# Edge layer of a graph network: the layer norm of a group two chunks later, and the collecting of a chunk behind the next spread

### Which function is being tuned?

```python
def _L2_gnn_ref(h, e, src, dst, W1, b1, W2, b2):
    x = jnp.concatenate([h[src], h[dst], e], axis=1)
    m = jax.nn.relu(x @ W1 + b1) @ W2 + b2
    h_new = jax.ops.segment_sum(m, dst, num_segments=h.shape[0])
    return h_new
...
x = _layernorm(x + _L0_gnn_ref(x, src, dst, ...))
x = _layernorm(x + _L1_gnn_ref(x, edge_weight, src, dst))
x = _layernorm(x + _L2_gnn_ref(x, edge_weight1, src, dst, ...))
x = _layernorm(x + _L3_gnn_ref(x, edge_index, ...))
```

### What does the change do?

DVE runs the layer norm of a finished group in the group's following chunk `k == 3` instead of `k == 1`; the two first sorting steps move one chunk earlier (chunks 1 and 2 instead of 2 and 3), so that chunk 3 is free of sorting. ACT's square root for the norm moves with it. On PE, `collect` of a chunk moves from the end of that chunk to the next one, behind the spread there; the turning and product of the node sums stay in the chunks 0 and 1. The loops run two turns longer. The branches for another split of the blocks (`PEG == 1`) are dropped.

```diff
-    SORT_AT = {2: {2: ("runs", 0), 3: ("ranks", 0), 4: ("half0", 0), 5: ("half1", 0), 6: ("runs", 1), 7: ("ranks", 1),
-                   8: ("half0", 1), 0: ("half1", -1)},
-               1: {4: ("runs", 0), 5: ("ranks", 0), 6: ("half0", 0), 8: ("half1", 0)}}[PEG]
-    KEYS_AT = {2: {6: 0, 1: -1}, 1: {10: 0}}[PEG]
-    FIRST = {2: -7, 1: -8}[PEG]
+    SORT_AT = {1: ("runs", 0), 2: ("ranks", 0), 4: ("half0", 0), 5: ("half1", 0), 6: ("runs", 1), 7: ("ranks", 1),
+               8: ("half0", 1), 0: ("half1", -1)}
+    KEYS_AT = {6: 0, 1: -1}
+    NORM_STEP = 3
+    FIRST = 1 - CPG
...
-                for c in range(FIRST, NCH + 2):
+                for c in range(FIRST, NCH + NORM_STEP + 1):
                     k, g = c % CPG, c // CPG
...
-                    if g >= 1 and k == 1:
+                    if g >= 1 and k == NORM_STEP:
                         root(L2, g - 1)
...
-                for c in range(FIRST, NCH + 2):
+                for c in range(FIRST, NCH + NORM_STEP + 1):
                     k, g = c % CPG, c // CPG
                     units = len(SUBS[c]) if 0 <= c < NCH else 0
                     if units:
                         unit(c, 0)
                     if 0 <= c + 2 < NCH:
                         spread(c + 2)
+                    if 0 <= c - 1 < NCH:
+                        collect(c - 1)
                     for n in range(1, units):
                         unit(c, n)
                     for n in range(units):
                         collect_unit(c, n)
                     sort(c)
-                    if 0 <= c < NCH:
-                        collect(c)
                     if g >= 1 and k < 2:
                         node_steps(L2, g - 1, "linear")[k]()
...
-                for c in range(FIRST, NCH + 2):
+                for c in range(FIRST, NCH + NORM_STEP + 1):
...
                     if g >= 1 and k == 0:
                         sums_to_cat(g - 1)
-                    if g >= 1 and k == 1:
+                    if g >= 1 and k == NORM_STEP:
                         finish(L2, g - 1, "linear")
```

More of the change, by code:

```diff
@@ L112, in build_program @@
     SUB = 6
-    SORT_AT = {2: {2: ("runs", 0), 3: ("ranks", 0), 4: ("half0", 0), 5: ("half1", 0), 6: ("runs", 1), 7: ("ranks", 1),
-                   8: ("half0", 1), 0: ("half1", -1)},
-               1: {4: ("runs", 0), 5: ("ranks", 0), 6: ("half0", 0), 8: ("half1", 0)}}[PEG]
-    KEYS_AT = {2: {6: 0, 1: -1}, 1: {10: 0}}[PEG]
-    FIRST = {2: -7, 1: -8}[PEG]
-    assert TILES % CHUNK == 0 and RUN % 2 == 0 and PEG * 2 <= GT and UNIT * P <= 2 * 768 and 2 * HALF == NPP
+    SORT_AT = {1: ("runs", 0), 2: ("ranks", 0), 4: ("half0", 0), 5: ("half1", 0), 6: ("runs", 1), 7: ("ranks", 1),
[3 more added lines that the diff above has]
+    FIRST = 1 - CPG
+    assert TILES % CHUNK == 0 and RUN % 2 == 0 and PEG == 2 and UNIT * P <= 2 * 768 and 2 * HALF == NPP
     COUNTS, WEIGHTS = "counts", "weights"
```

### What did one profiled run look like?

The page is one execution under the profiler, slowest core; times in us unless marked ns, Lnnn a source line. Parts: engine busy times, 40 slices in busy tenths (PEclk is TensorE's granted clock), DMA queues, the critical chain, the costliest instruction groups (busy, mean ns, idle before and its releaser), DMA issues.

```text
span 4153.6 us, 120268 instructions
## 1 busy us (share of the span) xinstructions
PE 3268.2 (79%) x52780; PEld 3172.3 (76%) x52780; DVE 2236.2 (54%) x3176; ACT 936.7 (23%) x1984; POOL 1537.0 (37%) x1262
## 2 busy tenths in 40 slices
PE   0637999999986777788847777777777777889898
PEld 0636999999976777777847777777777777888898
DVE  8956777777763000122377667777677677611122
ACT  0005777787750000000001111111111111100000
POOL 5477100000000000000068878888878888711100
PEclk9999999999987999999967777677777677789999
DMA  4414778777784999999933333333323333378797
GB/s 122 80 35 153 282 284 287 273 286 275 282 319 200 392 401 411 392 409 398 408 81 89 89 89 94 85 87 96 89 81 96 81 89 98 82 302 302 264 375 317
DMA packets 328276, 890.35 MB, mean 214 GB/s; under 512 B 118324, under 2 KB 193192, under 8 KB 298248
## 3 DMA queue, kind: packets, MB, share of 16 engines
q1 hardware_dynamic: 276520, 835.03, 54.2%
q0 software_dynamic: 44480, 47.34, 5.2%
q10 hardware_dynamic: 6832, 1.66, 0.2%
HBM read 633.93 MB, written 250.60 MB: 213 GB/s over the span
## 4 chain that ended last, share of the span: by engine, by line
PE 43%; DVE 22%; DMA 12%; issue 10%; DVEq 6%; POOL 2%; SPq 2%; ACT 1%; POOLq 1%; ACTq 0%
PE ps L1226 14%; DMA stream<-a_weights 9%; PE ps L1269 8%; PE ps L1199 6%; PE ps L1264 5%; DMA node_room<-sorted_edges 3%; DVE stream L2148 2%; PE ps L1374 2%; DVE stream L2060 2%; PE ps L1410 1%; DVEq L2109 1%; DVE stream L2083 1%; POOL stream L880 1%; DVE stream L2155 1%; PE ps L1362 1%
## 5 line engine op out<-in xcount | busy, mean ns | idle before, releaser
L902 POOL DMA_INDIRECT stream<-table,stream x990 | 1234.9, 1247 | 1974.8 <-DMA stream<-dst_run 1673.2
L1269 PE MATMUL ps<-stream,node_room 125*64 125x125 f32 x10000 | 596.0, 281 | 150.0 <-DMA stream<-a_weights 136.0
L1269 PEld LDWEIGHTS ps<-stream,node_room 125*64 125x64 f32 x10000 | 573.5, 143 | 169.1 <-issue 123.0
L1226 PE MATMUL ps<-operand_room 64*128 64x50 bf16 (+1 forms) x18750 | 633.6, 221 | 15.1 <-DVE operand_room L1775 7.9
L1226 PEld LDWEIGHTS ps<-operand_room 64*128 64x128 bf16 x18750 | 612.4, 164 | 39.9 <-DVE operand_room L1775 8.4
L1374 PE MATMUL ps<-stream 128*125 128x64 f32 x1980 | 330.7, 342 | 222.6 <-ACT stream L1107 222.5
L1374 PEld LDWEIGHTS ps<-stream 128*125 128x125 f32 x1980 | 318.3, 256 | 231.3 <-issue 231.3
L1011 ACT CAST stream<-ps 128x500 bf16<-128x500 f32 (+2 forms) x700 | 432.4, 635 | 190.8 <-PE ps L1226 159.4
L1011 ACT COPY stream<-ps 128x500 f32<-128x500 f32 (+2 forms) x700 | 423.7, 621 | 0.0
L1264 PE MATMUL ps<-operand_room,stream 125*125 125x192 bf16 x3750 | 324.4, 249 | 4.2 <-POOLq L559 4.2
L1870 DVE COPY total<-ps 125x320 f32<-125x320 f32 x20 | 9.8, 491 | 585.9 <-PE ps L1283 585.9
(11 more groups left out here) (270 smaller groups left out, 4016.9 us busy)
## 6 DMA issues: line engine op xcount, KB each, us to landing
stream<-a_weights SPq DMA_DIRECT2D x100, 3125.0 KB, 14.7
a_weights<-stream SPq DMA_DIRECT2D x500, 312.5 KB
stream<-a_counts SPq DMA_DIRECT2D x100, 1562.5 KB, 9.1
a_counts<-stream SPq DMA_DIRECT2D x500, 156.2 KB
node_room<-sorted_edges SPq DMA_DIRECT2D x120, 352.0 KB
stream<-dst_run SPq DMA_DIRECT2D x30, 1056.0 KB
stream<-table,stream POOLq DMA_INDIRECT x990
node_room<-sorted_edges SPq DMA_DIRECT2D x40, 256.0 KB
```

Source lines behind the costliest of these rows:

```text
L902: pool.indirect_dma_start(emsg[s][:, t, :], None, tables[L2][:, :], bass.IndirectOffsetOnAxis(src_t[j % 3][:, at:at + 1], 0))\
L1226: ins = pe.matmul(out if step == 0 else out[:, 1:2], low[s][rows_a, :, t], planes[s][rows_a, t // TI, what, :, t % TI], start=step == 0, s ...
L1269: ins = pe.matmul(ps_sum[SUM_BANK[b]][half:half + D, 0:Q], tab_in_of(k)[0:Q, h, :], a[0:Q, h, :], start=h < 2, stop=h >= NPP - 2)
```

### How fast was the old version?

| what | value |
|---|---|
| time, median of 3 runs | 4173.22 us (4169.18 to 4178.76) |
| the profiled execution: its time, its span | 4155.38 us, 4153.6 us |
| busy in the whole span: PE, DVE, ACT, POOL | 3268.2, 2236.2, 936.7, 1537.0 us |
| 2500 to 2900 us, in the edge layer: PE, DVE, ACT, POOL busy of 400 us | 303.36, 298.22, 46.19, 322.53 us |
| granted clock of PE there, share of full speed | 0.74 |
| gathers of POOL (L902): number, busy, mean of one | 990, 1234.9 us, 1247 ns |

### What was predicted before the run?

The prediction took POOL's gathers to bound the edge layer, so 126 us of waits removed on DVE would become waits for gathers: 4173 - 0 us, a few us either way. It forecast 4171 us, 8 times in 10 between 4152 and 4190.

### What happened to the run time?

Run time stayed within half a per cent, up by 0.5%.

The changed kernel takes 4194.3 us, median of 8 runs (4187.39 to 4203.24), the kernel before 4173.07 us, median of 8 (4169.18 to 4178.76): a ratio of 1.005 with a 95% interval of 1.0039 to 1.0061. It is slower by about 21 us. The profiled execution took 4190.56 us, with a span of 4188.8 us.

What follows compares the result with a forecast made beforehand.

Steps and rivals of the forecast that it cites:

- What bounds the layer: Edge layer: POOL's 990 gathers, 1536.5 us and never held up by a buffer, end it, not DVE or PE.
- Nearly all of that should go: DVE's waits: 105.0 us for PE's product in the norm and 21.0 us for collects ahead of L2148 nearly all vanish.
- the last gather lands when it did: End of POOL's gathers: unchanged, as the 126 us on DVE become waits for gathers; net gain 0 us.
- The way to the slower side: POOL's four gather buffers: the collect's delay exhausts them, a few us per group, about 4195 us; chance of slower 0.17.
- The tail: Behind the last gather: last add, collect, product and norm keep the same links; last add had started 1.5 us after it.
- The term for DVE's disturbance of the gathers: POOL's gathers, 1235 us: about 300 us above 936 us undisturbed comes from DVE's long instructions, and the sum stays.
- the way to the faster side: POOL's gathers: DVE's less packed work disturbs them less, a tenth of 300 us off, 4143 us; chance of faster 0.25.

### Why was the prediction wrong?

**The main cause.** The kernel became 21 us slower, where the prediction said unchanged, because the moved collect makes DVE wait 175.0 us for buffers of one-hot slots, where it waited 21.0 us before. The spread here is the matmuls on PE that bring the targets' half of a later chunk, and the collect is the matmuls that sum a chunk's messages by its one-hot slots. The change ties a knot between DVE and PE. In its turn `c` (one round of the loop) DVE adds the target half of chunk `c + 1` (L2141), and later in the same turn writes that chunk's slots (L2148) into one of two buffers, for which the collect of chunk `c - 1` must be done. Before, that collect was issued at the end of its own turn, ahead of the next spread. After, it stands on PE in turn `c`, behind a spread that waits for DVE's add of this very turn. So add, spread, collect and slots follow one another in every chunk. One round of it, from the timeline of the changed kernel near the end of the layer, all engines, of which the four links are shown (start, duration, engine and instruction, idle before it):

```profile
3596.00 0.89 DVE L2141 TENSOR_TENSOR stream<-stream,ps 128x704 f32<-128x704 f32 x1
...
3596.95 2.20 PE L1362 MATMUL ps<-edge_room,stream 125*128 125x64 bf16 x33 [1.71 <-DVE stream L2141]
...
3598.97 4.86 PE L1374 MATMUL ps<-stream 128*125 128x64 f32 x22
...
3603.86 1.61 DVE L2148 TENSOR_TENSOR stream<-slot_f,stream 128x1375 f32<-128x1375 f32 x1 [5.40 <-PE ps L1374]
```

PE has waited 1.71 us for the add, the spread takes 2.2 us, the collect 4.86 us, and the slots begin when it ends, 7.9 us after the add began; DVE stood idle for 5.40 us of them. Such waits are not made up in the last group, which has no sorting step to fill the time. There a chunk took DVE 8.9 us before, from one add of a gathered half (L2155) to the next:

```profile
3594.30 0.89 DVE L2155 TENSOR_TENSOR stream<-stream 128x704 f32<-128x704 f32 x1
...
3603.18 0.89 DVE L2155 TENSOR_TENSOR stream<-stream 128x704 f32<-128x704 f32 x1
```

and 13.0 us after:

```profile
3642.00 0.89 DVE L2155 TENSOR_TENSOR stream<-stream 128x704 f32<-128x704 f32 x1
...
3654.98 0.89 DVE L2155 TENSOR_TENSOR stream<-stream 128x704 f32<-128x704 f32 x1
```

So DVE, which used to catch up with the gathers in the last group, comes 10 us late to the end; and as its collects are late, POOL waits 33.8 us for free gather buffers.

Three runs show that it is this. With the collect moved in front of the spread, and all else as changed, the waits fell from 175.0 to 13.6 us and the kernel took 4173.4 us, ratio 0.9993 (0.9984 to 1.0003) to the kernel before. With a third buffer of slots and the collect left where the change has it, the waits were gone and the kernel took 4182.0 us. With the collect moved behind the spread and nothing else changed, the waits were 176.2 us and the kernel took 4213.7 us. The moved norm does not make the loss: alone it took 4176.5 us, ratio 1.0007 (0.9995 to 1.0019). Nor does a lower clock of TensorE: in the kernel with the third buffer the granted clock from 2500 to 2900 us was 0.68 of full speed, below the 0.71 of the changed kernel, and most of the loss was gone.

**What bounds the layer: right for the kernel before.** The prediction said that POOL's gathers, issued back to back for 1536 us, end the edge layer, so that time saved on DVE turns into waits for gathers. With the norm moved alone that is what happened: the 105 us of waiting for the product went, the waits for gathers grew from 18.0 to 135.3 us, and the time stayed.

**The step that failed: "Nearly all of that should go".** The prediction counted 105.0 us of waits for the product and 21.0 us of waits for collects ahead of the slots as removed. The first went (3.0 us were left, at the very end). The second was the very wait that the change lengthens, and it came to 175.0 us. The prediction followed the moved collect forward, to the gather buffers that it frees for POOL, but not backward, to what now stands in front of it on PE. The wait was in the rows that it read. With it, "the last gather lands when it did" failed too: from the first to the last the gathers took 15 us longer than before.

**The way to the slower side: the wrong buffers.** The prediction saw that a later collect could make POOL run out of its four gather buffers, at about 4195 us. The time fits by luck, the cause does not. POOL did wait, 33.8 us, and in the trace these waits are part of how the loss comes about; but with a fifth gather buffer they fell to 7.4 us and the kernel took 4204.3 us, no faster. Without the waits ahead of the slots they were gone with four buffers: 0.6 us with the third buffer of slots, none with the collect in front of the spread.

**The tail: not the same links in time.** The prediction let the last add of a gathered half start 1.5 us after the last gather, as before, and counted on the same tail behind it. It started 10.4 us after, since DVE was itself late and no longer waited for that gather.

**The term for DVE's disturbance of the gathers: right in size.** The prediction put 300 us of the gathers' time down to DVE's instructions beside them, and held the whole sum to be fixed at 1235 us. The gathers were busy for 1234.9 us before and 1219.3 us after; with the norm moved alone 1241.1 us, with the collect in front of the spread 1239.8 us. So the way to the faster side that it named, fewer disturbed gathers, did come in the changed kernel, by 15.6 us of the 30 us that it asked for, and was outweighed by POOL's 32.3 us of further waits. The Trainium skill, "SBUF — State Buffer", section "Who interferes with whom", says that a VectorE instruction with two SBUF inputs contends with a GpSimd instruction that reads SBUF; section "Summary: rules for kernel authors" of the same page of the Trainium skill says that the second to issue blocks until the first is done. A place in the trace of the kernel before fits this rule, if a gather counts as an instruction that reads SBUF, which the section does not say:

```profile
2756.18 2.37 DVE L2083 TENSOR_TENSOR stream<-stream 128x4250 bf16<-128x4250 bf16 x1
2756.66 2.70 POOL L902 DMA_INDIRECT stream<-table,stream  x1 [0.30 <-issue]
```

The gather, issued 0.5 us into DVE's `tensor_tensor` with two inputs in SBUF, took 2.70 us, where the median is 0.945 us. The section "Who interferes with whom" of the Trainium skill also tells of a probe in which `tensor_tensor` did not stall a DMA; the gather here was lengthened beside one. That all of the 300 us come from DVE was not tested by a run.

**What stays open.** With three buffers of slots and the collect behind the spread the kernel was still 1.0016 (1.0006 to 1.0026) of before. With the same buffers and the collect at the end of its chunk it was 1.0003 (0.9992 to 1.0014). The runs do not tell these two apart for sure. Their granted clocks from 2500 to 2900 us differ, 0.68 against 0.75, but whether that is the difference was not tested. Also open is why the collect moved alone is 19 us slower than with the norm moved as well (4213.7 against 4194.3 us).

### What carries over to other kernels?

When an instruction moves to a later place on an in-order engine, look in both directions: at who waits for it, and at what now stands ahead of it and for whom that waits. If the instruction ahead waits for the engine that the moved one is to release, two buffers are no slack any more; here a swap of two calls undid the loss, and one more buffer took away the waits and most of the loss. And before a wait is taken away, find the engine that ends the stage: 105 us off an engine that was not the bound gave nothing.

### What did the runs show that was not expected?

TensorE's granted clock fell with the place of the collect, and not with DVE's waits for slots. From 2500 to 2900 us it was 0.74 of full speed before, 0.76 with the norm moved alone and 0.75 with the collect in front of the spread. With the collect behind the spread it was lower in every kernel: 0.71 in the changed one, 0.65 with the collect moved alone, 0.70 with a fifth gather buffer and 0.68 with a third buffer of slots, where the waits for slots were gone. Each is a mix of the two levels, 1.2 and 2.4 GHz.

It did not fall because PE waited more. Ahead of the spread (L1362) PE waited for DVE's add for 135 us before, 328 us in the changed kernel, 225 us with the collect in front and 286 us with the collect alone, which does not rank these clocks. But the collect used to wait too, for the ReLU of its chunk: 222.5 us before, 181.0 us with the collect in front, and nothing in the other two. Taken together, PE waited 358 and 406 us at the two places in the kernels with the higher clock, and 328 and 286 us in those with the lower one. Which of the two, clock or waiting, follows from the other was not tested. One matmul of the collect took 342, 348, 330 and 367 ns on average in these four kernels: where the clock was lower the collect, a link of the knot, was longer too.
